# Head sums by transposing products, more of the front on GpSimd, and four weight units decoded ahead in place of five

## The diff under test

- `sum_heads` sets `is_transpose=True` on its 256 accumulating products with the identity; numbers of products and operands stay.
- GpSimd takes over from VectorE: the low halves of the second part of the projection weights (ScalarE now scales them in place first), products 2 and 6, the difference of unit 7, and the low halves of the turned rows 0 and 1. Its row biases move to the front of its list.
- ScalarE writes the turned rows in fp32 too for all four row tiles.
- Ten fp16 products (`keep_warm`) are added on TensorE between the head sums 0 and 1 and the output projection; the head sum 3 moves ahead of the transposes of x1.
- Four units, not five, are decoded in the front (unit 1 is loaded and decoded earlier), so from turn 2 on each turn decodes the unit before the one that it decoded, and one more is left for the last turns.

```diff
@@ -371,11 +372,12 @@
             load_unit(0)
             for k in range(KT):
                 load_weights(k)
+            load_unit(1)
             sp.dma_start(bv, bv_d.partition_broadcast(P)).then_inc(biases_loaded, 16)
             sp.dma_start(bo, bo_d.partition_broadcast(P)).then_inc(biases_loaded, 16)
             sp.dma_start(rows, x_rows.rearrange("t p n -> p t n")).then_inc(rows_loaded, 16)
             sp.dma_start(WO[:, :], wo_d).then_inc(wo_loaded, 16)
-            for u in range(1, ALL_UNITS):
+            for u in range(2, ALL_UNITS):
                 load_unit(u)
             for rt in range(TT):
                 if rt == TT - 1:
@@ -392,6 +394,11 @@
                 pool.wait_ge(x_hi, k + 1)
                 nc.gpsimd.tensor_tensor(xt[:, 1, k, :], xs[:, k, :], xt[:, 0, k, :], ALU.subtract).then_inc(x_lo, 1)
 
+            def weights_low(k):
+                pool.wait_ge(wqkv_hi, KT + k + 1)
+                nc.gpsimd.tensor_tensor(wqkv[:, 1, 1, k, :], wraw[:, 1, k, :], wqkv[:, 1, 0, k, :],
+                                        ALU.subtract).then_inc(wqkv_lo_pool, 1)
+
             def rows_bias(rt):
 
                 if rt == 0:
@@ -401,6 +408,8 @@
 
             for k in range(KT):
                 x_low(k)
+            for k in range(KT):
+                weights_low(k)
             def product(n):
 
                 rt, tt = divmod(n, TT)
@@ -411,7 +420,8 @@
 
             def difference(u):
 
-                pool.wait_ge(pool_angles_ready, 1)
+                pool.wait_ge(pool_angles_ready, POOL_DIFFERENCES.index(u) + 1)
+                ge(pool, dif_used, u - 3)
                 to, of_queries, of_keys = difference_operands(u, pool_queries)
                 nc.gpsimd.tensor_tensor(to, of_queries, of_keys, ALU.subtract).then_inc(dif_ready_pool, 1)
@@ -422,9 +432,9 @@
 
             def turned_low(rt):
 
-                pool.wait_ge(ot_kept, rt - TT // 2 + 1)
+                pool.wait_ge(ot_kept, rt + 1)
                 nc.gpsimd.tensor_tensor(ot[:, rt % 2, 1, :], ot32[:, rt % 2, :], ot[:, rt % 2, 0, :],
-                                        ALU.subtract).then_inc(ot_lo_pool, 1)
+                                        ALU.subtract).then_inc(ot_lo, 1)
 
             steps = {"wo_low": wo_low, "turned_low": turned_low, "rows_bias": rows_bias, "product": product, "dif": difference}
             for step, n in POOL_ORDER:
@@ -437,6 +447,12 @@
                 act.wait_ge(wraw_loaded[c][k], 16)
                 nc.scalar.activation(wqkv[:, c, 0, k, :], wraw[:, c, k, :], ACT.Copy, scale=W_SCALE).then_inc(wqkv_hi, 1)
 
+            def second_weights_high(k):
+                act.wait_ge(wraw_loaded[1][k], 16)
+                nc.scalar.activation(wraw[:, 1, k, :], wraw[:, 1, k, :], ACT.Copy, scale=W_SCALE).then_inc(wraw_scaled, 1)
+                act.wait_ge(wraw_scaled, k + 1)
+                nc.scalar.activation(wqkv[:, 1, 0, k, :], wraw[:, 1, k, :], ACT.Copy).then_inc(wqkv_hi, 1)
+
             def square(k):
 
                 act.wait_ge(job_ready, k + 1)
@@ -449,7 +465,7 @@
 
             def sine(u):
                 if u in POOL_DIFFERENCES:
-                    act.wait_ge(dif_ready_pool, 1)
+                    act.wait_ge(dif_ready_pool, POOL_DIFFERENCES.index(u) + 1)
                 else:
                     act.wait_ge(dif_ready, differences_by_vector(u + 1))
                 nc.scalar.activation(dif[:, u % 4, :], dif[:, u % 4, :], ACT.Sin, scale=HALF_TURN).then_inc(sin_ready, 1)
@@ -477,9 +493,8 @@
             def turned(rt):
                 act.wait_ge(sum_ready, rt + 1)
                 ge(act, att_ready, rt - 1)
-                nc.scalar.activation(ot[:, rt % 2, 0, :], row_bank[rt], ACT.Copy, scale=O_SCALE).then_inc(ot_hi, 1)
-                if rt >= TT // 2:
-                    nc.scalar.activation(ot32[:, rt % 2, :], row_bank[rt], ACT.Copy, scale=O_SCALE).then_inc(ot_kept, 1)
+                nc.scalar.activation(ot[:, rt % 2, 0, :], row_bank[rt], ACT.Copy, scale=O_SCALE)
+                nc.scalar.activation(ot32[:, rt % 2, :], row_bank[rt], ACT.Copy, scale=O_SCALE).then_inc(ot_kept, 1)
 
             def keep_high(rt):
@@ -567,7 +582,7 @@
                 weights_high(0, k)
             steps = {"square": square, "root": root, "sine": sine, "rescore": rescore, "wo_split": wo_split, "turned": turned,
                      "keep_high": keep_high, "narrow": narrow, "whi": weight_high, "spread": spread, "table": table_of, "deviation": lambda half: deviation(range(2 * half, 2 * half + 2), 0), "x1": standardise_x1,
-                     "weights_high": lambda k: weights_high(1, k), "prepared": lambda _: act.wait_ge(prepared, 2)}
+                     "weights_high": second_weights_high, "prepared": lambda _: act.wait_ge(prepared, 2)}
             for step, n in SCALAR_ORDER:
                 steps[step](n)
             for t in range(LAST):
@@ -674,7 +689,13 @@
                             pool_queries, by_tile[0][:, in_bank, queries], ROUND,
                             by_tile[1][:, in_bank, queries], ALU.subtract, ALU.subtract).then_inc(pool_angles_ready, 1)
                 else:
-                    own.tick(nc.vector.scalar_tensor_tensor(mine, turns, ROUND, mine, ALU.subtract, ALU.subtract))
+                    in_bank = UNITS - 1 - TT
+                    by_tile = [v.rearrange("p (t n) -> p t n", t=count) for v in (turns, mine)]
+                    own.tick(nc.vector.scalar_tensor_tensor(by_tile[1][:, :in_bank], by_tile[0][:, :in_bank], ROUND,
+                                                            by_tile[1][:, :in_bank], ALU.subtract, ALU.subtract))
+                    dve.wait_ge(dif_ready_pool, 1)
+                    nc.vector.scalar_tensor_tensor(pool_queries, by_tile[0][:, in_bank], ROUND, by_tile[1][:, in_bank],
+                                                   ALU.subtract, ALU.subtract).then_inc(pool_angles_ready, 1)
                 own.wait()
 
             def difference(u):
@@ -818,12 +839,6 @@
                 nc.vector.tensor_scalar(rows[:, 3, :], rows[:, 3, :], stat[:, S_LAST + 6:S_LAST + 7],
                                         stat[:, S_ROOT + 3:S_ROOT + 4], ALU.subtract, ALU.mult).then_inc(out_ready, 1)
 
-            def turned_low(rt):
-
-                dve.wait_ge(ot_hi, rt + 1)
-                nc.vector.scalar_tensor_tensor(ot[:, rt % 2, 1, :], row_bank[rt], O_SCALE, ot[:, rt % 2, 0, :],
-                                               ALU.mult, ALU.subtract).then_inc(ot_lo, 1)
-
             def keep_low(rt):
                 dve.wait_ge(x1_hi, rt + 1)
                 nc.vector.scalar_tensor_tensor(
@@ -877,9 +892,9 @@
             own.done(nc.vector.memset(stat[:, S_EPS:S_EPS + 1], 4.0 * LN_EPS))
             steps = {"rotate": rotate, "value": value, "norm_inverse": norm_inverse, "norm": normalise, "scores": scores,
                      "product": product, "prepare": prepare, "dif": difference,
-                     "weights_low_0": lambda k: weights_low(0, k), "weights_low_1": lambda k: weights_low(1, k),
+                     "weights_low_0": lambda k: weights_low(0, k),
                      "add": add_attention, "ln": first_norm,
-                     "turned_low": turned_low, "keep_low": keep_low, "dq": dequantise, "wlo": weight_low, "add_ffn": lambda half: add_ffn(range(2 * half, 2 * half + 2)),
+                     "keep_low": keep_low, "dq": dequantise, "wlo": weight_low, "add_ffn": lambda half: add_ffn(range(2 * half, 2 * half + 2)),
                      "seed": lambda _: newton_seed(range(0, 2), 1), "step": lambda v: newton_step(range(0, 2), v),
                      "shift": lambda _: (own.wait(), shift(range(0, 2)).then_inc(shift_ready, 1)), "last_rows": lambda _: last_rows()}
             for step, n in VECTOR_ORDER:
@@ -939,7 +954,7 @@
                         break
                     for a, b in ((0, 0), (1, 0), (0, 1)):
                         if a == 1:
-                            pe.wait_ge(wqkv_lo, part * KT + kt + 1)
+                            pe.wait_ge(wqkv_lo_pool if part else wqkv_lo, kt + 1)
                         if b == 1:
                             pe.wait_ge(x_lo, kt + 1)
                         for k in JOBS_OF[part]:
@@ -952,14 +967,14 @@
                         if b == 1:
                             pe.wait_ge(x_lo, KT)
                         if a == 1:
-                            pe.wait_ge(wqkv_lo, (part + 1) * KT)
+                            pe.wait_ge(wqkv_lo_pool if part else wqkv_lo, KT)
                         last = nc.tensor.matmul(job[k], wqkv[:, part, a, KT - 1, col:col + P], xt[:, b, KT - 1, :],
                                                 start=False, stop=a == 1)
                     last.then_inc(job_ready, 1)
 
             def project_values(pair):
                 if pair == 0:
-                    pe.wait_ge(wqkv_lo, 2 * KT)
+                    pe.wait_ge(wqkv_lo_pool, KT)
                 for t in range(2):
```

(73 more changed lines are left out.)

## What the kernel has to compute

```python
def attention(x):                       # 16 heads of 32, 8 key/value heads
    q, k, v = x @ Wq.T + bq, x @ Wk.T + bk, x @ Wv.T + bv    # split by heads
    q, k = rotary(q), rotary(k)
    k, v = repeat(k, 2, heads), repeat(v, 2, heads)
    feats = lambda t: concat([sin(p), cos(p)]) / sqrt(32)  # p = (t/|t|) @ rand_matrix.T
    kv = einsum('bhsf,bhsd->bsfd', feats(k), v)            # summed over heads
    out = einsum('bhsf,bsfd->bhsd', feats(q), kv)
    return out.reshape(b, s, 512) @ Wo.T + bo

def ffn(x):                             # 4-bit weights with a scale per 32, 4096 wide
    gate, up = x @ Wg.T, x @ Wu.T
    gelu = tanh(0.79788 * (gate + 0.044715 * gate**3)) * gate * 0.5 + gate * 0.5
    return (gelu * up) @ Wd.T

x = layernorm(x + attention(x))
x = layernorm(x + ffn(x))
```

## Baseline

| | |
|---|---|
| median of 2 runs | 385.2 us (350.45 and 419.96) |
| the profiled execution | 350.02 us, span 348.1 us (cores 345.6 to 348.1) |
| mean granted clock of the cores | 0.989 to 0.997 |
| busy, PE / PEld | 336.3 us (97%) / 190.4 us (55%) |
| busy, DVE / ACT / POOL | 310.6 (89%) / 192.0 (55%) / 34.9 us (10%) |
| chain that ended last | PE 79%, DVE 11%, issue 6%, DMA 2%, ACT 2% |

### Its profile

The page is one execution under the profiler, slowest core; times in us unless marked ns, Lnnn a source line. Parts: engine busy times, 40 slices in busy tenths (PEclk is TensorE's granted clock), DMA queues, the critical chain, the costliest instruction groups (busy, mean ns, idle before and its releaser), DMA issues.

```text
span 348.1 us, 5266 instructions; the slowest of 8 cores (345.6 to 348.1 us)
## 1 busy us (share of the span) xinstructions
PE 336.3 (97%) x1890; PEld 190.4 (55%) x1890; DVE 310.6 (89%) x626; ACT 192.0 (55%) x306; POOL 34.9 (10%) x24
## 2 busy tenths in 40 slices
PE   5999999999999999999999999999999999999992
PEld 1439679698777444444444444444444444467760
DVE  0789999899889999999999999999999999997575
ACT  1556896665764565464455455364455455544355
POOL 0600696702000000000000000000000000000000
PEclk9899999999999999999999999999999999999999
DMA  7994010015114423332332332332333313400003
GB/s 174 307 281 146 1 33 2 0 41 134 40 30 123 121 63 121 119 122 66 118 121 62 121 119 79 107 121 81 101 121 123 116 65 122 121 31 2 0 2 121
DMA packets 17545, 32.86 MB, mean 94 GB/s; under 512 B 1904, under 2 KB 2288, under 8 KB 17392
## 3 DMA queue, kind: packets, MB, share of 16 engines
q1 hardware_dynamic: 16944, 31.48, 29.8%
q10 hardware_dynamic: 576, 1.05, 1.0%
HBM read 31.48 MB, written 1.05 MB: 93 GB/s over the span
## 4 chain that ended last, share of the span: by engine, by line
PE 79%; DVE 11%; issue 6%; DMA 2%; ACT 2%; ACTq 0%
PE bank L1058 37%; PE bank L1068 18%; PE bank L1026 8%; PE bank L947 4%; PE bank L1007 3%; DVE weights L856 3%; PE bank L1043 3%; DMA zone_a<-xblk 2%; PE bank L979 2%; PE bank L967 2%; DVE zone_c L903 1%; DVE zone_d L873 1%; PE bank L956 1%; DVE zone_c L894 1%; DVE fp_bits L849 1%
## 5 line engine op out<-in xcount | busy, mean ns | idle before, releaser
L1058 PE MATMUL bank<-x_transposed,zone_a 128*128 128x512 f16 (+1 forms) x384 | 65.0, 326 | 0.6 <-DVE zone_c L907 0.6
L1058 PE MATMUL bank<-x_transposed,weights 128*128 128x512 f16 (+1 forms) x360 | 64.6, 336 | 0.0
L856 DVE SCALAR_TENSOR_TENSOR weights<-fp_bits,scale_ring 128x1024 f32<-128x1024 fp8e5 x48 | 59.3, 1235 | 0.2
L1058 PEld LDWEIGHTS bank<-x_transposed,zone_a 128*128 128x128 f16 x384 | 37.4, 98 | 27.5 <-issue 1.5
L1058 PEld LDWEIGHTS bank<-x_transposed,weights 128*128 128x128 f16 x360 | 35.1, 98 | 28.2 <-issue 0.6
L514 ACT ACTIVATE zone_c<-bank 128x512 f32<-128x512 f32 (+1 forms) x39 | 20.0, 514 | 42.8 <-PE bank L1058 42.7
L1058 PE MATMUL bank<-x_transposed,zone_b 128*128 128x512 f16 x192 | 42.7, 379 | 0.0
L560 ACT ACTIVATE zone_d<-zone_c 128x512 f16<-128x512 f32 (+1 forms) x39 | 21.5, 551 | 36.0 <-DVE zone_c L907 36.0
L494 ACT ACTIVATE codes<-code_ring 128x512 uint8<-128x512 uint8 x48 | 29.8, 621 | 7.7 <-DVE weights L856 5.0
L1068 PE MATMUL bank<-zone_a,zone_d 128*128 128x512 f16 x144 | 33.5, 379 | 0.0
L1068 PE MATMUL bank<-weights,zone_d 128*128 128x512 f16 x144 | 33.5, 379 | 0.0
(11 more groups left out here) (115 smaller groups left out, 465.3 us busy)
## 6 DMA issues: line engine op xcount, KB each, us to landing
code_ring<-codes SPq DMA_DIRECT2D x48, 256.0 KB, 3.0
scale_ring<-scales SPq DMA_DIRECT2D x48, 256.0 KB, 2.7
zone_a<-wqkv ACTq DMA_DIRECT2D x4, 256.0 KB, 9.4
zone_a<-xblk SPq DMA_DIRECT2D x4, 256.0 KB, 9.1
zone_a<-wqkv SPq DMA_DIRECT2D x4, 256.0 KB, 10.3
rows<-x_rows SPq DMA_DIRECT2D x1, 1024.0 KB, 17.1
wo_rows<-wo SPq DMA_DIRECT2D x1, 1024.0 KB, 19.0
out<-rows SPq DMA_DIRECT2D x4, 256.0 KB, 2.1
```

The lines of the kernel that those rows point to most:

```text
L856: nc.vector.scalar_tensor_tensor(by_nibble(two(W32, u, UW)), by_nibble(two(BITS, u, UW).bitcast(F8)), FP4_BITS * FFN_SCALE, two(SCL, u, UC ...
L1058: last = nc.tensor.matmul(ps[:, lo:hi], hidden_weight(c, m, kt, a, nt), xt[:, h, kt, lo:hi], start=(kt == 0 and a + h == 0), stop=(kt == K ...
```

## Forecast, written ahead of the run

The prediction took TensorE as the tight engine ahead of the first turn and VectorE as setting the pace of later turns. It summed 350.0 - 3.5 (shorter front) + 2 (stall for unit 5) = 348.5 us, between 341 and 356.

## Timing with the edit

Slower: a run takes 5.8% more time than it did.

The changed kernel takes 372.61 us, the kernel before 352.78 us (medians of 11 and 10 runs); without the slowest executions (395 us, and 376 and 420 us) the ratio is 1.058, with a 95% interval of 1.054 to 1.062. It is slower, outside the forecast range of 341 to 356 us.

A forecast was written before the change was run, and what follows sets the result against it.

The forecast's parts named there:

- The front is 3.5 us shorter: Ahead of the first turn: first gate product at about 86 us in place of 89.8, counted as 3.5 us earlier.
- what VectorE loses (about 11 us): VectorE ahead of the turns: four weight differences, two products, one difference, two turned halves and a decoded unit fewer, about 11 us.
- 256 sum products of 113 ns, 70 to 85 ns as transposes: TensorE's head sums in the front: as transposes some 70 to 85 ns each in place of 113, saving 7 to 11 us.
- A stall of up to 4 us for unit 5, of which 2 count: Turn 4: TensorE waits up to 4 us for the later-decoded unit 5's low half; 2 counted, as VectorE paces later turns.
- The further turns keep their load: Turns after the unit 5 stall: load unchanged, so no time was added or taken off for them.
- The way to a slower end: Long transpose runs drop TensorE's clock to 0.5, sums gain nothing, projections half rate, whole stall: 358 us; over 2% slower: 0.16.

## Afterwards

### Why the prediction was wrong

The change made the kernel 5.8% slower (medians 372.6 and 352.8 us), where a gain of 0.4% was forecast (348.5 us, within 341 to 356). Two places in the lists of steps are the cause. They are priced on cores at full clock, which here means a mean granted clock of 0.94 or more, as most cores had a lower one in these runs. With four units decoded ahead of the turns in place of five, every unit comes a turn later: putting the fifth unit back alone made these cores 11.8 us shorter (median span 355.1 against 366.9 us). And the decode of unit 1 stands ahead of the norm's inverse, on which all sines wait: moving that decode, with the two steps that split its unit, behind the products of scores and values gave 6.8 us (360.1 us). Both together gave 348.1 us, 1.0 over the 347.1 of the kernel before. So they are as large as the loss; the gain that the change was made for is missing as well, and for that a third place, ahead of the x1 rows, is the likely cause (below).

**The front is 3.5 us shorter: failed.** It became 10.1 us longer on the slowest cores (first gate product at 99.9 against 89.8 us), 8.0 us in the median over the cores. The step that failed was to add up what VectorE loses (about 11 us) and to leave out what was put at a critical place of its list. The moved decode waits 6.1 us for codes that ScalarE narrows behind the second part of the weights and unit 0. Then it takes 6.4 us in place of 2.3, as GpSimd works beside it: its shifts take 1.05 to 1.31 us in place of 0.22, and 0.22 again once GpSimd's biases are moved away. The Trainium skill, page "SBUF — State Buffer", section "Who interferes with whom", says that `tensor_scalar` on VectorE can run in a mode that takes the port pair shared with GpSimd, and that whoever issues first holds it for its whole instruction. The trace agrees, with slow shifts about as long as one GpSimd addition (1.24 us). TensorE then stood still for 8.5 us (43.7 to 52.2 us), and the clock fell:

```profile
46.00:48.00 2.00, 0.00 (x0) 0.84 0.02 4
48.00:50.00 2.00, 0.00 (x0) 0.50 0.00 0
...
66.00:68.00 2.00, 2.00 (x12) 0.54 0.00 0
68.00:70.00 2.00, 2.00 (x21) 1.00 0.00 0
```

(The changed kernel, stretches of TensorE: PE busy and count, granted clock.) At 0.50, 1.2 GHz, the 32 direction records took 7.1 us, against 3.8 before, and the norm products 3.6 against 1.9. This is the slowest core; on the other seven the clock was back sooner, the directions took 3.8 to 4.4 us and the first sums were at full clock. With the decode moved, the first gate products came at 87.2 and 91.5 us on two cores, on either side of the 87.1 to 89.6 of the eight cores of the kernel before: the late decode explains the lost front, and no clear gain stood behind it.

**256 sum products of 113 ns, 70 to 85 ns as transposes: wrong twice.** There are 4 tiles of 4 by 8 products, 128 in all, not 256. Without the transposing mode each is two records, which I counted as two products; the records of the transposes, 119 ns each for x1, are one a product. The mode thus halves the time: 64 products took 7.15 us with it and 14.45 without, 14.6 us for all, more than the 7 to 11 of the prediction. Little of it reaches the end: taking the mode away cost cores at full clock 3.3 us. The rest goes into waits behind it, which the prediction did not have. In the changed kernel TensorE waits 4.5 us for the rows of x1, with both edits 7.2 us, and the clock is 0.50 when the projection starts after that; without the transposing mode that wait is gone. The rows come late because VectorE's new list puts weight units ahead of them: from the end of its last product to ScalarE's writing of the rows it takes 3.9 us in the kernel before, 9.5 us in the changed one (the low halves of units 0 and 1, 3.2 us, and the decode of unit 2, 2.3 us, came in between) and 12.2 us with both edits. This third place is read from the traces; no run took it away.

**A stall of up to 4 us for unit 5, of which 2 count: the mechanism held, the size did not.** The prediction had TensorE wait for this unit's low half in a half turn, as its decode comes a turn later, and took half of it off, since VectorE sets the pace of later turns. The wait was 4.05 us on TensorE, and with the products at a lower clock behind it (4.42 us in place of 2.78 for 24) the half turns cost 5.9 us more on the slowest core and 7.0 on the others. VectorE's pace absorbed nothing, since TensorE ran without a wait there before.

**The further turns keep their load: failed.** They do up to turn 31, the first half turn of the last chunk, where a second unit is now left. VectorE there does one unit more in a turn half as long:

```profile
333.57 1.22 DVE L882 TENSOR_TENSOR zone_a<-weights,zone_a 128x1024 f16<-128x1024 f32 x1
334.71 1.22 DVE L871 SCALAR_TENSOR_TENSOR weights<-fp_bits,scale_ring 128x1024 f32<-128x1024 fp8e5 x1
335.84 0.41 DVE L909 SCALAR_TENSOR_TENSOR zone_c<-zone_c,bank 128x256 f32<-128x256 f32 x1
```

The tile of the next turn (L909, then L922 behind one more low half) waits behind both, TensorE waits 3.81 us for it, and its clock falls to 0.50, so that 24 gate and up products take 5.26 us in place of 2.78. That place makes up 6.3 of the 6.7 us that the part behind the half turns lost. With five units in the front this wait and that for unit 5 were gone.

**The way to a slower end: half right.** The prediction's own way to 358 us was that long runs of transposes let the clock fall. It had the clock at 0.50 and the whole stall, but the transposes are not what let the clock fall in the changed kernel: there it rose to 1.00 at about 68 us, in the middle of the first transposing sums, and stayed there through the 64 of the second half. It fell in idle stretches, at 46 to 48 us, ahead of the x1 transposes, and in the wait that ends at 339 us. What forced the idle time were the places in the lists. One thing is left: with both edits the clock fell to 0.50 on one of the two cores at full clock at 50.3 us, half a microsecond into the first transposing sums and behind waits of 1.3 and 1.1 us, and was back at 53.8 us while they ran on; on the other core it stayed at 1.00. Whether the transposes had a part in that fall, no run shows.

What stays open: how the 6.8 us for the moved decode divide. GpSimd's collision cost 4.1 us in the decode, and with the decode moved it still costs 2.1 us in the norm's steps behind it (3.4 us in place of 1.3 on one core), so by an estimate from these rows some 2 us of the 6.8 are the collision, and the rest is the wait for the codes and the decode's own 2.3 us. With GpSimd's biases moved instead the decode took 2.3 us, but cores at full clock were only 0.8 us shorter, less than their spread, as GpSimd's later steps then came later. And no run shows what the change is worth with the weight units put behind the x1 rows.

### What to carry to other kernels

Before a step is moved ahead in an engine's list, look at what it waits for and who stands behind it: a decode of 2.3 us ahead of the step that all sines need cost 9.8 us at that step. Work that is left out ahead of a loop has to be placed somewhere, and a plan that shifts by one comes up short at its first deadline and at its last turn; an idle TensorE that drops its clock adds to both. Time saved on the busiest engine is worth only what the next rows to arrive allow: of 14.6 us saved on TensorE, 3.3 reached the end. And count products in the code, not in the records: an fp32 product is two of them.

### What the runs showed of the hardware

- The transposing mode halves an fp32 product of 128x128: 112 ns in place of 226 ns, with weight loads of 139 to 142 ns in place of 190 to 192.
- Beside GpSimd's additions, VectorE's steps on tiles in SBUF took longer: `tensor_scalar` on 128x256 uint16 1.05 to 1.31 us in place of 0.22, `scalar_tensor_tensor` on 128x256 fp32 1.27 to 1.50 us in place of 0.43.
- A run of transposes didn't keep the clock down: 64 of them ran at 1.00 from 80.5 to 87.6 us, and the clock rose from 0.50 to 1.00 while such sums ran (on core 7 of the kernel with both edits at about 53.8 us, with nothing but them on TensorE since 49.8 us). Where the first sums started at 0.50, they lost as much without the mode as with it: 16.5 and 16.9 us in place of 14.45, and 9.45 us in place of 7.15. The Trainium skill, page "TensorE: Matmul & The Clock Gate", section "Part 4: PE-mode transpose", has it that the full clock does not engage for transposes; the measurement differs and decides here.
- In the experiments most cores had stretches at a granted clock of 0.81, a third level beside 0.50 and 1.00 (core 0 of the kernel with both edits: 0.81 from 100 to 140 us, 0.82 to 200, 1.00 from there on). The same page names such a state, 13/16 of the clock for a die with three or more busy cores, in its Part 1 ("The HAM clock gate"). The level agrees; it was absent from the first profiles of the changed kernel and the kernel before, where the eight cores had mean clocks of 0.94 to 0.97 and 0.99 to 1.00, so it isn't there whenever all cores are busy.
